# Distances between edge steps, window loads and node steps in a four-layer graph kernel

### Which function is being tuned?

```python
h = relu(layernorm(x)); x = x + L0(h)   # first layer (kind 0)
h = relu(layernorm(x)); x = x + L1(h)   # second layer (kind 1)
h = relu(layernorm(x)); x = x + L2(h)   # third layer (kind 2)
h = relu(layernorm(x)); x = x + L3(h)   # fourth layer, gated, batch norm; not touched
# L0: out = h @ root + bias + sum over 8 relations of segment_mean(h[src] @ weight[r], dst)
# L1: out = h @ self_weight + segment_sum(h[src] @ W[edge_type], dst), W from 2 bases
# L2: out = segment_sum(tensor_product(h[src], edge_attr), dst) / sqrt(10)
```

### What was edited?

Inside `fused`, the names LEAD, AHEAD and GATHERED take values of their own for each layer. Before, all three layers had LEAD = 5, AHEAD = 2 and GATHERED = 9 (how many edge steps are gathered ahead). Now the first layer has 3, 1 and 7, and the second and third have 4, 2 and 8. The buffers stay four deep (BUFS = 4), and the instructions of each step are the same.

```diff
@@ def fused(name, kind, x_in, x_out, weights, node_weight=None)
                 dense = kind == 0 or kind == 1
+                LEAD, AHEAD = ((3, 1), (4, 2), (4, 2))[kind]
+                GATHERED = LEAD + 4
+                assert LEAD >= AHEAD + 2 and LAST_STEPS >= GATHERED
```

### Where does the old version spend its time?

The page is one execution under the profiler, slowest core; times in us unless marked ns, Lnnn a source line. Parts: engine busy times, 40 slices in busy tenths (PEclk is TensorE's granted clock), DMA queues, the critical chain, the costliest instruction groups (busy, mean ns, idle before and its releaser), DMA issues. The chain is left out here.

```text
span 2539.3 us, 58068 instructions
## 1 busy us (share of the span) xinstructions
PE 2123.7 (84%) x13440; PEld 1696.4 (67%) x13440; DVE 2012.8 (79%) x4951; ACT 1758.9 (69%) x4708; POOL 1465.4 (58%) x1927
## 2 busy tenths in 40 slices
PE   2999999999769999848877763999999999998454
PEld 2999999999669999837666652555555555554333
DVE  6899999999857888759999972788888888887332
ACT  1566666666469999857877744888888888886332
POOL 4576767765477666168888846765555555510221
PEclk9999999999989999979999985999999999999655
DMA  3476666666569999847888874555454555542998
GB/s 86 124 200 185 186 186 187 186 185 181 163 190 300 295 299 295 252 141 220 260 257 263 261 233 140 160 157 152 150 151 150 152 154 154 154 134 91 384 409 312
DMA packets 494088, 516.56 MB, mean 203 GB/s; under 512 B 55864, under 2 KB 410688, under 8 KB 493952
## 3 DMA queue, kind: packets, MB, share of 16 engines
q1 hardware_dynamic: 448480, 398.16, 49.7%
q0 software_dynamic: 45472, 116.88, 16.0%
HBM read 335.68 MB, written 179.14 MB: 203 GB/s over the span
## 5 line engine op out<-in xcount | busy, mean ns | idle before, releaser
L946 POOL DMA_INDIRECT wide<-x_w,src_at x392 | 388.1, 990 | 140.0 <-issue 93.7
L860 PE MATMUL psum<-wide,sel 128*128 128x128 f32 x2352 | 412.3, 278 | 18.6 <-DMA wide<-rows_later 9.9
L860 PEld LDWEIGHTS psum<-wide,sel 128*128 128x128 f32 x2352 | 346.6, 196 | 50.4 <-issue 39.7
L859 PE MATMUL psum<-w_all,nhT 128*128 128x128 f32 x1568 | 309.1, 279 | 24.7 <-DMA wide<-rows_later 8.1
L859 PEld LDWEIGHTS psum<-w_all,nhT 128*128 128x128 f32 x1568 | 238.9, 193 | 35.1 <-issue 18.9
L1605 POOL DMA_INDIRECT wide<-x_w,src_at x196 | 204.6, 1044 | 82.4 <-issue 45.7
L830 POOL TENSOR_SCALAR sel<-ids,rel_now 128x128 f32<-128x128 f32 x392 | 232.8, 606 | 20.0 <-POOL rel_now L824 10.1
L1605 POOL DMA_INDIRECT wide<-x_w,dst_at x196 | 199.6, 1018 | 64.5 <-issue 63.9
L946 POOL DMA_INDIRECT wide<-in_x,src_at x180 | 174.7, 970 | 79.9 <-issue 41.9
L910 DVE BATCH_NORM_STATS2 o_st<-wide 128x6 f32<-128x256 f32 x588 | 205.7, 412 | 0.7 <-DVE wide L1304 0.3
L1473 PE MATMUL psum<-w_all,masked 128*128 128x128 f32 x1600 | 186.7, 278 | 12.7 <-DVE masked L1241 10.8
(11 more groups left out here) (186 smaller groups left out, 5648.1 us busy)
## 6 DMA issues: line engine op xcount, KB each, us to landing
wide<-x_w SPq DMA_DIRECT2D x192, 520.0 KB, 20.5
wide<-rows_later SPq DMA_DIRECT2D x1176, 64.0 KB
x_w<-wide SPq DMA_DIRECT2D x98, 520.0 KB
rows_later<-wide SPq DMA_DIRECT2D x147, 256.0 KB
x_w<-wide POOLq DMA_DIRECT2D x49, 520.0 KB
wide<-rows_first SPq DMA_DIRECT2D x392, 64.5 KB
wide<-in_x SPq DMA_DIRECT2D x49, 512.0 KB
out_x<-wide POOLq DMA_DIRECT2D x49, 512.0 KB, 7.3
```

Source lines behind the costliest of these rows:

```text
L859: pe.matmul(o, nhT[:, c, j * P:(j + 1) * P], node_w, start=True, stop=False)
L860: mm = pe.matmul(o, sel[:, c, j, :], win[:, i.phase, c * J + j, 0:D], start=node_w is None and not added, stop=j == J - 1 or not added)
L946: pool.indirect_dma_start(gx_[:, e.phase, k, :], None, x_in, bass.IndirectOffsetOnAxis(src_at[:, a, k:k + 1], 0)).then_inc(ga[a], 16)
```

### What were the times without the change?

| | before |
|---|---|
| time, median of 3 runs | 2543.49 us (2540.68 to 2548.18) |
| profiled execution, its own time | 2543.01 us |
| span of that execution | 2539.3 us |
| mean granted TensorE clock | 0.925 |
| first layer, 550 to 575 us: PE, DVE, ACT, POOL busy of 25.00 | 23.99, 24.19, 15.20, 17.75; DMA share 0.63 |
| second layer, 900 to 925 us: the same | 24.81, 20.23, 24.73, 16.57; DMA share 0.97 |
| third layer, 1300 to 1325 us: the same | 19.83, 24.43, 19.82, 21.05; DMA share 0.87 |
| fourth layer, 1800 to 1825 us: the same | 23.89, 20.02, 20.98, 14.24; DMA share 0.45 |
| SyncE's queue, waits at the message store (L797) | 27.4 us for ACT L1094, 20.2 us for DVE L1259, 43.2 us for DVE L1290 |

### What was expected?

SyncE's queue was taken as the second layer's hidden limit, with store landings entering its loop. Terms 71 + 22 + 20 + 7 - 15 gave 105 us at most, taken as 92 us: 2635 us, range 2570 to 2700 us.

### Faster or slower?

The kernel now needs 11.5% more time.

| | before | after |
|---|---|---|
| time, median | 2542.09 us (2537.17 to 2548.18, 4 runs) | 2836.01 us (2830.51 to 2846.41, 4 runs) |
| ratio | | 1.1152, 95% interval 1.1134 to 1.117 |
| span of the profiled execution | 2539.3 us | 2829.0 us |
| mean granted TensorE clock | 0.925 | 0.89 |
| first layer, with what stands ahead of it | 695.0 us | 839.8 us (+144.8) |

What follows compares the result with a forecast made beforehand.

Steps and rivals of the forecast that it cites:

- put at 5 us in all: First layer: 0 to 10 us for windows a step later, a few for the first node step, about 2 us removed.
- a loop of two steps: First layer with AHEAD = 1: windows, selection, sums, products and second sums chain about two steps long; 0 to 10 us.
- 1.57 us a step: Second layer: store-to-first-window-load time grows from 2.35 us to the fourth layer's 3.92 us; 45 bodies give 71 us.
- a share of 20 us for busier DMA engines: Second and third layer: landings take longer at DMA 0.97 and 0.87 against 0.45 in the fourth; 20 us more.
- less 6 us: Second layer: one edge-only and one node-only step removed against one full step, about 6 us saved.
- The term of 0.48 us a step, 22 us: Third layer: store to first window load grows from 3.44 us to the fourth layer's 3.92 us; 45 bodies give 22 us.
- The rival that was named: 256 KB message store lands within the existing 2.35 us, no wait; about 2529 us; faster by over 0.3% had chance 0.09.
- Gains from shorter heads and tails: Steps removed at layer ends: about 2 us in the first layer, 6 us and 7 us in second and third.

### Why was the prediction wrong?

The forecast was 2635 us, slower, within 2570 to 2700 us; it came to 2836 us. The direction was right, the size less than a third.

**The main cause of the missing time: the first layer, put at 5 us in all, cost 144.8 us,** about 140 of the 201 us between forecast and measurement. This is the step that failed. The change lowered AHEAD, the number of steps by which a node step's eight windows of message rows are loaded ahead, from 2 to 1 in this layer, and LEAD, the edge steps in hand, from 5 to 3. The prediction saw that windows asked for one step ahead close a loop of two steps (windows, selection, sums, products, second sums), found it about as long as two steps of 12.7 us, and charged 0 to 10 us. It left out the longer branch of the same loop. TensorE's products release the messages on ScalarE, and ScalarE takes its program in order: behind the messages stand three square roots that VectorE needs before it can make the masks (4.87 us) and the last residual. SyncE's queue waits for both before it loads windows again. With the change VectorE stood 97.2 us for the first of these roots between 150 and 750 us; before it was 0.2 us between 150 and 620 us. The loop took 31.04 us for two steps instead of 25.4.

Three runs show it. With AHEAD 1 and the old LEAD 5 in the first layer and the other layers as before, the kernel took 2695.26 us, and with LEAD 3 there 2691.88 us; the first layer took 843.0 us both times. So AHEAD is the cause and not LEAD. With the whole change and only the first root moved ahead of the messages it took 2825.05 us, since the wait passed on to the next root. With all three moved it took 2691.68 us and the first layer 705.6 us instead of 839.8, at the same LEAD and AHEAD. Without the roots behind the messages the first layer costs 10.6 us more than before, near the few us of the forecast; the roots behind the messages made the rest. The Trainium skill, "PSUM — Partial Sum Buffer", section "Engine vs sequencer instructions", says that the queues of ScalarE and VectorE are strict first in, first out; the row of the root, directly behind the messages at 325.13 us although its input was ready at 318.78 us, agrees.

A part of the loop is TensorE's clock. It stood idle from 308 to 313 us, waiting for the selection, and was granted 0.53 in the next stretch, its lower level of 1.2 GHz, for the sums (windows of the kernel after: us, then PE, PEld, DVE, ACT and POOL busy, clock, DMA share, GB/s):

```profile
308.00:313.00 5.00, 0.02 (x1) 0.00 (x0) 4.89 (x9) 4.94 (x13) 2.98 (x7) 1.00 0.61 191
313.00:316.50 3.50, 3.41 (x16) 3.44 (x17) 2.70 (x5) 0.27 (x1) 2.68 (x3) 0.53 0.44 110
316.50:324.00 7.50, 7.50 (x69) 7.50 (x68) 3.96 (x11) 0.00 (x0) 4.98 (x8) 0.99 0.59 159
```

Four matmuls of the sums then take 0.85 us instead of 0.45 us, 1.6 us for the four such groups, in one of two steps; that is 1.6 of the 5.6 us by which the loop grew. Over 200 to 600 us the clock was 0.92 after and 1.00 before, and 1.00 again with the three roots moved: it fell with the idle time and came back with it, and adds to the loss.

**Second layer: right in mechanism, and near in size.** The prediction said that SyncE's queue, with hardly a wait before, would take the landing of a 256 KB store into its serial loop, 1.57 us a step. The mean from store to window load grew from 2.67 to 4.51 us, by 1.84 us, and the layer by 75.2 us, against 71 us and a share of 20 us for busier DMA engines, less 6 us. Two errors partly cancel in this: the 2.35 us it started from is one step and below the mean of 2.67, and the landing cost more than in the fourth layer (4.51 us against 3.94). With LEAD 5 and AHEAD 3 in the second and third layer, where the loads again wait for the store directly ahead of them but with one more step of cover, the second layer still took 61 us more than before, and TensorE waited for windows only 6.7 us between 740 and 1050 us: the queue's loop, not late windows, is most of it.

**Third layer: right in mechanism, too small in size.** The term of 0.48 us a step, 22 us, measured 69.9 us. The mean from store to window load grew from 3.21 to 5.01 us, by 1.80 us. About 1.09 us of the difference to 0.48 is the landing, which the sum took from the fourth layer (3.92 us from store to load); 0.23 us is the row of 3.44 us before, above the mean. And late windows add to it: TensorE waited 96.7 us for them between 1370 and 1750 us, and with AHEAD 3 and LEAD 5 the layer took 47 us more than before and not 70. With the message store issued ahead of the window loads, LEAD kept at 4, the third layer took 439.2 us, as before (441.6), and the second 441.4 us (395.4 before); so in the third layer the wait for the landing is the cause, not fewer edge steps in hand.

Why a landing takes longest in the third layer was not tested. In the kernel after, the message stores whose landing the trace shows took 2.4 us in the median in the second layer (930 to 1260 us, DMA share 0.79) and in the fourth (1900 to 2500 us, 0.52), and 4.4 us in the third (1390 to 1750 us, 0.71), so a busier DMA share, on which the prediction put 20 us, does not by itself order them. In the third layer the queue issues a 520 KB store of finished nodes right ahead of the message store, in the second it does not; that this delays the landing is likely but not shown. The Trainium skill, "DMA: Bandwidth & Descriptors", section "Anatomy of one DMA — SWDGE (gpsimd) path", puts one transfer that GpSimd issues at about 2 us plus bytes over 436 GB/s, most of the 2 us being the confirmation by the target memory. For 256 KB that is an estimate of 2.6 us; these stores are issued by SyncE, and the medians of 2.4 us lie near it, the 4.4 us well above.

**The rival that was named** (the store lands within the 2.35 us already there, 2529 us) did not occur: SyncE's queue waited 57.6 us for landings in 37 steps of the second layer. The stores themselves often did land in about the 2.35 us (median 2.4), but the loads do not start at the landing: in the fourth layer, with landings of 2.4 us, the first load comes 3.94 us after the store, about 1.5 us behind the landing.

**Gains from shorter heads and tails** (15 us forecast) did not show where runs allow a look: in the first layer LEAD 3 against 5 with AHEAD 1 made no difference (843.0 us both), and the third layer took 439.2 us both with LEAD 5 as before and with LEAD 4 and the message store ahead of the loads.

### What carries over to other kernels?

A prefetch distance is a term in a loop: a loop that spans n steps must be shorter than n steps, and every in-order engine on it brings along whatever stands ahead of the needed instruction in its program. Before lowering a distance, follow the longest branch of that loop through every engine until it comes back to the issue, small instructions such as square roots included; before raising it again, see whether a reordering within one engine takes a link out. And where a queue issues a load that waits for the store right before it, the landing adds to the queue's own loop, whatever cover the load itself has. That costs time where the queue has none to spare, as in the second and third layer (2.6 and 3.3 us of waits in stretches of 310 and 320 us before); the fourth layer has the same order, but its queue waited 284.5 us for messages between 1600 and 2200 us.

### What did the runs show of the hardware?

- Eight window loads cost SyncE's queue 3.95 to 4.6 us to issue in most of the rows shown, and in the kernel before about 1.2 us more pass between the node load and the first of them; with the message store and the node load this filled a step of 6.9 us in the second layer before, at a DMA share of 0.97. The issuing queue is a resource like an engine, though the page's busy shares don't list it.
- Equal 256 KB stores landed in 2.3 to 4.8 us (median 2.4) in the second layer, 3.3 to 5.5 us (median 4.4) in the third and 2.3 to 2.4 us in the fourth, in one execution and at DMA shares of 0.79, 0.71 and 0.52.
- An idle stretch of 5 us on TensorE ahead of the sums was followed by a granted clock of 0.53 over the next 3.5 us and 0.99 over the 7.5 us after that.
